# A ring of seven places for turned pairs, and another order of work in the last unit

### What is the reference?

```python
h = jnp.maximum(_layernorm(x, axis=-1), 0.0)
q, k = (h @ Wq.T).reshape(B, N, 12, 32), (h @ Wk.T).reshape(B, N, 12, 32)
v = (h @ Wv.T + bv).reshape(B, N, 12, 32)
a = jnp.einsum('bnhd,bmhd->bhnm', q, k) * 384 ** -0.5 + adj[:, None]
a = jnp.where(jnp.all(a == 0, axis=-1)[..., None], -jnp.inf, a)
a = jnp.nan_to_num(jax.nn.softmax(a, axis=-1))
x = x + jnp.einsum('bhnm,bmhd->bnhd', a, v).reshape(B, N, 384) @ Wo.T + bo
```

### What does the change do?

Four things. (1) `blocks` gets two more places for pairs: odd units write pairs 0 and 1 to places 5 and 6, so that pair 0 waits for the move of two units ago, and pair 2 is the first to wait for that of the unit before. The room comes from the value weights of layer 1, which now take the place of layer 0's key weights. (2) The last unit writes its heads to places that are free (the two free places, the staging tile of the late weights, the adjacency tiles of other graphs); only head 9 waits for the last move. Its last turns go to six banks, among them the four of the scores; order, and division between ScalarE (8 copies) and VectorE (4), are changed. (3) The shares and the third group of heads of the last unit have banks of their own, and the shares go ahead of the product. (4) `project_out` runs the two products with the high half of the heads first, and waits for the low half only after them.

```diff
+FREED = 6
+LAST_ORDER = (0, 1, 2, 3, 4, 5, 6, 11, 7, 8, 9, 10)
+SCALAR_COPIES = (0, 2, 4, 6, 8, 9, 10, 11)
...
-        own_weights = [(0, n) for n in "qkvo"] + [(1, n) for n in "qkv"]
+        own_weights = [(0, n) for n in "qkvo"] + [(1, n) for n in "qk"]
...
+        w_high[1, "v"], w_low[1, "v"] = w_high[0, "k"], w_low[0, "k"]
...
+        PLACE = PAIR * TILES * TILES * HEAD
+        FREE_PLACES = 2
+        blocks = sb("blocks", [P, QUADS, (MOVED // PAIR + FREE_PLACES) * PLACE])
...
+        def place_of(u, pair):
+
+            return pair if u.k % 2 == 0 or pair >= FREE_PLACES else pair + MOVED // PAIR
+
+        def first_place(u):
+
+            return FREE_PLACES if u.k % 2 else 0
...
         def probT_of(head):
+
             if head >= MOVED:
                 return probT[:, head - MOVED, :, :].rearrange("p a b -> p (a b)")
-            return blocks[:, :, :].rearrange("p a b -> p (a b)")[:, head * TILES * N:(head + 1) * TILES * N]
+            if head < QUADS:
+                return blocks[:, head, MOVED // PAIR * PLACE:(MOVED // PAIR + FREE_PLACES) * PLACE]
+            if head < QUADS + 2:
+                return late_staging[:, (head - QUADS) * TILES * N:(head - QUADS + 1) * TILES * N]
+            if head < QUADS + 5:
+                return bias[head - QUADS - 2][:, :, :].rearrange("p a b -> p (a b)")
+            return blocks[:, 0, 0:TILES * N]
...
+        def bank_of_share(u, part):
+
+            if u.k == LAST:
+                return score_bank[3] if part else score_bank[1]
+            return misc_bank[BANK_OF["share"][part]]
+
+        def heads_of(u, part):
+
+
+            if u.k == LAST and part:
+                return score_bank[2][:, 0:N]
+            return values_bank[:, 0:(2 - part) * N]
+
+        def bank_of_last(n):
+
+
+            if n <= FREED:
+                return score_bank[0] if n == FREED else misc_bank[BANK_OF["last"][n % 2]]
+            return misc_bank[1] if n == FREED + 1 else score_bank[(n - FREED - 1) % GROUP]
...
# ScalarE, end of the last unit
-                (exps, 7, 11), (copy_last, 7, 6), (copy_last, 7, 8), (copy_share, 7, 0), (copy_last, 7, 10),
-                (heads_high, 7, 0), (copy_share, 7, 1), (heads_high, 7, 1),
+                (exps, 7, 11), (copy_last, 7, 6), (copy_last, 7, 8), (copy_last, 7, 9), (copy_last, 7, 10), (copy_last, 7, 11), (copy_share, 7, 0),
+                (copy_share, 7, 1), (heads_high, 7, 0), (heads_high, 7, 1),
...
# VectorE, turn_blocks
                 if pair == 0:
-                    if u.k > 0:
-
-                        wait_moved(dve, u.before(1))
-                    else:
-
-                        dve.wait_ge(pool_low_done, 2)
-                n = PAIR * TILES * TILES * HEAD
+                    if u.k > 1:
+
+                        wait_moved(dve, u.before(2))
+                    if u.k == 0:
+
+                        dve.wait_ge(pool_low_done, 1)
+                if pair == FREE_PLACES and u.k > 0:
+
+                    wait_moved(dve, u.before(1))
+                place = place_of(u, pair) * PLACE
...
# VectorE, end of the last unit
-                (negate_scores, 7, 11), (copy_last, 7, 5), (result, 6, 0), (copy_last, 7, 7), (copy_last, 7, 9),
-                (share_last, 7, 0), (result, 6, 1), (share_last, 7, 1), (scale_heads, 7, 0), (copy_last, 7, 11),
-                (heads_low, 7, 0), (scale_heads, 7, 1), (heads_low, 7, 1), (result, 7, 0), (result, 7, 1),
+                (negate_scores, 7, 11), (copy_last, 7, 5), (share_last, 7, 0), (copy_last, 7, 7), (share_last, 7, 1), (result, 6, 0), (scale_heads, 7, 0), (heads_low, 7, 0), (result, 6, 1),
+                (scale_heads, 7, 1), (heads_low, 7, 1), (result, 7, 0), (result, 7, 1),
...
# TensorE, project_out
-                pe.wait_ge(heads_split_done, u.count(PARTS, part + 1))
+                pe.wait_ge(heads_high_done, u.count(PARTS, part + 1))
...
-                for k in range(CH)[part_groups(part)]:
-                    for n, (r, w) in enumerate(((headsT_low, high), (headsT_high, low), (headsT_high, high))):
-                        mm = nc.tensor.matmul(misc_bank[BANK_OF["out"][i]][:, 0:H], r[:, k, where], w[:, k, :],
-                                              start=(k == 0 and n == 0), stop=(k == CH - 1 and n == 2))
+                into = misc_bank[BANK_OF["out"][i]][:, 0:H]
+                groups = range(CH)[part_groups(part)]
+                for k in groups:
+                    for n, w in enumerate((low, high)):
+                        nc.tensor.matmul(into, headsT_high[:, k, where], w[:, k, :], start=(k == 0 and n == 0), stop=False)
+
+                pe.wait_ge(heads_split_done, u.count(PARTS, part + 1))
+                for k in groups:
+                    mm = nc.tensor.matmul(into, headsT_low[:, k, where], high[:, k, :], start=False, stop=(k == CH - 1))
...
# TensorE, end of the last unit
-                (turn_last, 7, 6), (turn_last, 7, 7), (turn_last, 7, 8), (turn_last, 7, 9), (turn_last, 7, 10),
-                (end_out, 6, 1), (weigh_values, 7, 0), (turn_last, 7, 11), (spread_share, 7, 0),
-                (spread_share, 7, 1), (weigh_values, 7, 1), (begin_out, 7, 0), (end_out, 7, 0), (begin_out, 7, 1),
+                (turn_last, 7, 6), (turn_last, 7, 7), (turn_last, 7, 8), (turn_last, 7, 9), (turn_last, 7, 10), (turn_last, 7, 11), (spread_share, 7, 0), (weigh_values, 7, 0), (spread_share, 7, 1), (end_out, 6, 1),
+                (weigh_values, 7, 1), (begin_out, 7, 0), (end_out, 7, 0), (begin_out, 7, 1),
                 (end_out, 7, 1),
```

More of the change, by code:

```diff
@@ L126, in build @@
         probT = sb("probT", [P, TURNED, TILES, N])
-        blocks = sb("blocks", [P, QUADS, MOVED * TILES * TILES * HEAD])
+        PLACE = PAIR * TILES * TILES * HEAD
+        FREE_PLACES = 2
+        blocks = sb("blocks", [P, QUADS, (MOVED // PAIR + FREE_PLACES) * PLACE])
         moved = sb("moved", [P, QUADS, MOVED * TILES * TILES * HEAD])
@@ L243, in probT_of, with copied_last, wait_copied_last @@
                 return probT[:, head - MOVED, :, :].rearrange("p a b -> p (a b)")
-            return blocks[:, :, :].rearrange("p a b -> p (a b)")[:, head * TILES * N:(head + 1) * TILES * N]
+            if head < QUADS:
[5 more added lines that the diff above has]
+            return blocks[:, 0, 0:TILES * N]
+        def copied_last(n):
+            by = int(n not in SCALAR_COPIES)
+            return by, sum(int(m not in SCALAR_COPIES) == by for m in range(n + 1))
+        def wait_copied_last(engine, n):
+            by, count = copied_last(n)
+            engine.wait_ge(last_copied[by], count)
+        def bank_of_share(u, part):
[10 more added lines that the diff above has]
+            return misc_bank[1] if n == FREED + 1 else score_bank[(n - FREED - 1) % GROUP]
         def wait_moved(engine, u):
@@ L342, in move_blocks @@
                     return
+                if u.k == 0:
+                    sync.wait_ge(pool_low_done, 2)
+                places = slice(first_place(u) * PLACE, (first_place(u) + MOVED // PAIR) * PLACE)
                 sync.wait_ge(blocks_done, u.count(MOVED // PAIR, MOVED // PAIR))
@@ L351, in move_blocks @@
                         sync.dma_start(moved[to * HEAD:(to + 1) * HEAD, of, :],
-                                       blocks[of * HEAD:(of + 1) * HEAD, to, :]
+                                       blocks[of * HEAD:(of + 1) * HEAD, to, places]
                                        ).then_inc(blocks_moved[u.k % 2], 16)
@@ L524, in _ @@
             for stage, k, i in (
-                (add_half, 7, 2), (add_half, 7, 3), (add_rest, 7, 1), (add_half, 7, 4), (heads_low, 6, 0),
-                (heads_low, 6, 1), (add_half, 7, 5), (add_output_bias, 7, 0), (add_rest, 7, 2),
+                (add_half, 7, 2), (add_half, 7, 3), (add_rest, 7, 1), (add_output_bias, 7, 0), (add_half, 7, 4),
+                (heads_low, 6, 0), (heads_low, 6, 1), (add_half, 7, 5), (add_rest, 7, 2),
             ):
@@ L556, in late_weights_high @@
                     act.wait_ge(late_loaded, 16 * (u.t + 1))
-                    if name == "o":
+                    if name in "vo":
                         act.wait_ge(qk_ready, CH * B)
@@ L570, in copy_share @@
                 nc.scalar.activation(sharesT[:, groups, :].rearrange("p a n -> p (a n)"),
-                                     misc_bank[BANK_OF["share"][part]][:, 0:(2 - part) * N], ACT.Copy
+                                     bank_of_share(u, part)[:, 0:(2 - part) * N], ACT.Copy
                                      ).then_inc(sharesT_copied, 1)
@@ L611, in copy_probT, with copy_last @@
                                      ).then_inc(probT_copied, 1)
-            def copy_last(u, step):
-                if u.k < LAST or step % 2:
+            def copy_last(u, n):
+                if u.k < LAST or copied_last(n)[0] == 1:
                     return
-                act.wait_ge(last_turned, step + 1)
-                if step < MOVED:
+                act.wait_ge(last_turned, n + 1)
```

(74 more changed lines are left out.)

### Where does the old version spend its time?

How to read it: one execution, slowest core, us unless ns; L and a number is a source line. 1 busy time by engine, 2 the same in 40 slices (tenths; PEclk the granted TensorE clock), 3 DMA queues, 4 the chain that set the end, 5 groups by cost and what they waited for, 6 DMA issues and landing times.

```text
span 232.6 us, 5592 instructions; the slowest of 8 cores (227.3 to 232.6 us)
## 1 busy us (share of the span) xinstructions
PE 195.3 (84%) x1712; PEld 160.9 (69%) x1712; DVE 181.4 (78%) x583; ACT 171.1 (74%) x526; POOL 170.3 (73%) x177
## 2 busy tenths in 40 slices
PE   0396996699899989988999899998999886399865
PEld 0295895696688678876789578876886675267644
DVE  2447699988999699959997899969986998155642
ACT  2716689988899898988888886898798859536240
POOL 1109989879799997998799978896888498608500
PEclk9999798599999999999999999999999999679979
DMA  5998402997389546965489229920993068900101
GB/s 143 250 291 236 109 2 47 228 248 181 103 198 249 125 124 148 256 154 135 100 221 224 50 50 243 238 61 20 237 243 93 3 147 249 281 7 0 49 22 68
DMA packets 18590, 33.93 MB, mean 146 GB/s; under 512 B 3200, under 2 KB 13184, under 8 KB 18560
## 3 DMA queue, kind: packets, MB, share of 16 engines
q1 hardware_dynamic: 18560, 33.57, 55.7%
HBM read 8.13 MB, written 1.57 MB: 42 GB/s over the span
## 4 chain that ended last, share of the span: by engine, by line
PE 23%; DVE 20%; issue 19%; SPq 18%; ACT 10%; DMA 7%; POOL 2%; DVEq 0%; ACTq 0%; POOLq 0%
SPq L351 16%; PE misc_bank L1115 8%; DVE neg L776 7%; DVE blocks L797 7%; DMA moved<-blocks 6%; ACT prob L597 5%; PE misc_bank L1158 5%; PE values_bank L1036 3%; PE misc_bank L1140 3%; DVE headsT L896 2%; PE misc_bank L1006 2%; SPq L305 1%; PE misc_bank L1088 1%; DMA rows<-x 1%; ACT qk L664 1%
## 5 line engine op out<-in xcount | busy, mean ns | idle before, releaser
L597 ACT ACTIVATE prob<-neg,guard 128x256 f32<-128x256 f32 x192 | 95.0, 499 | 3.2 <-DVE blocks L797 2.9
L433 POOL TENSOR_TENSOR half<-neg 128x512 f32<-128x512 f32 x48 | 61.3, 1287 | 14.8 <-DVE guard L776 13.4
L776 DVE CUSTOM_DVE_ANT_0 neg<-score_bank,bias 128x256 f32<-128x256 f32 x192 | 70.1, 413 | 0.7 <-PE score_bank L977 0.5
L797 DVE STREAM_TRANSPOSE blocks<-prob 128x1024 f32<-128x1024 f32 x35 | 41.8, 1223 | 12.7 <-DMA moved<-blocks 12.7
L597 ACT ACTIVATION_READ_ACCUMULATOR prob<-neg,guard 128x1 f32 x192 | 36.6, 191 | 0.0
L442 POOL TENSOR_TENSOR half<-half 128x512 f32<-128x512 f32 x24 | 31.0, 1291 | 0.7
L977 PE MATMUL score_bank<-qk 32*128 32x256 f32 (+1 forms) x408 | 28.2, 315 | 3.2 <-DVE guard L776 3.2
L1036 PE MATMUL values_bank<-moved,values 128*32 128x256 f32 x280 | 22.6, 411 | 9.7 <-DMA moved<-blocks 6.0
L977 PEld LDWEIGHTS score_bank<-qk 32*128 32x128 f32 (+1 forms) x408 | 20.3, 186 | 10.7 <-DVE guard L776 4.5
L1036 PEld LDWEIGHTS values_bank<-moved,values 128*32 128x32 f32 x280 | 9.6, 116 | 18.2 <-DMA moved<-blocks 7.5
L470 POOL TENSOR_TENSOR headsT_low<-headsT,headsT_high 128x512 fp32r<-128x512 f32 (+1 forms) x14 | 14.2, 1017 | 10.3 <-ACT headsT_high L674 10.3
(11 more groups left out here) (106 smaller groups left out, 553.6 us busy)
## 6 DMA issues: line engine op xcount, KB each, us to landing
moved<-blocks SPq DMA_DIRECT2D x112, 160.0 KB, 3.2
qk<-qk SPq DMA_DIRECT2D x28, 128.0 KB, 2.4
qk<-qk SPq DMA_DIRECT2D x28, 64.0 KB, 2.1
rows<-x SPq DMA_DIRECT2D x4, 384.0 KB, 10.3
out<-rows SPq DMA_DIRECT2D x8, 192.0 KB, 2.5
bias<-adj SPq DMA_DIRECT2D x4, 256.0 KB, 11.1
late_staging<-w0q SPq DMA_DIRECT2D x3, 192.0 KB, 5.5
blocks<-w0v SPq DMA_DIRECT2D x1, 576.0 KB, 10.2
```

The lines of the kernel that those rows point to most:

```text
L433: nc.gpsimd.tensor_tensor(half[:, step % GROUP:step % GROUP + PAIR, :, :], n[:, :, :, 0:N // 2], n[:, :, :, N // 2:N], ALU.add).then_inc(h ...
L597: nc.scalar.activation(prob[:, (u.k * HEADS + step) % PROB, q, :], neg[:, step % NEG, q, :], ACT.Exp, scale=-1.0, bias=guard[u.k % 2][:, g ...
L776: nc.vector.tensor_tensor_reduce(out=neg[:, step % NEG, q, :], in0=score_bank[step % GROUP][:, q * N:(q + 1) * N], in1=bias[u.t][:, q, :], ...
L797: nc.vector.transpose(blocks[:, :, pair * n:(pair + 1) * n].rearrange("p a (b i) -> p b a i", i=HEAD), prob[:, at:at + PAIR, :, :].rearran ...
```

### How fast was the old version?

| | before |
|---|---|
| time, median of 3 runs | 233.23 us (231.96 to 234.85) |
| the profiled execution: its time, and the span of its slowest core | 234.43 us, 232.6 us |
| TensorE busy in the span | 195.3 us (84%) |
| VectorE busy | 181.4 us (78%) |
| ScalarE busy | 171.1 us (74%) |
| GpSimd busy | 170.3 us (73%) |
| the chain that ended last: SyncE's issues of the 16 transfers (L351) | 16% of the span |
| the same: flight of the transfers, moved<-blocks | 6% of the span |
| VectorE's idle time before L797 (pair turning), ended by moved<-blocks | 12.7 us in 6 waits |

### Faster or slower?

The kernel now needs 5.8% less time.

The kernel after takes 219.36 us (median of 4 runs, 218.72 to 220.19) beside 232.59 us for the kernel before on the same chip: a ratio of 0.942 (95% interval 0.934 to 0.950), some 13 us less. The span of the slowest core in the profiled execution falls from 232.6 to 217.4 us.

What follows compares the result with a forecast made beforehand. The prediction took the move of the turned pairs to close a loop of about 24.5 us, with TensorE limiting the gain. Sum: 233.2 - 9.5 (loop) - 2 (last unit) = 221.7 us; predicted 222 us, range 217 to 228.

Steps and rivals of the forecast that it cites:

- a closed loop: Second graph to seventh unit: period about 24.5 us, closed by the move (13.9 us) after the turning of pairs (10.7 us).
- The size of the loop's gain: Loop of the units: about 1.6 us saved in each of six units, 9.5 us in all.
- Where the gain stops: Loop of the units: TensorE, busy 22.57 of 24.5 us, was expected to stop the gain at 22.8 to 23 us.
- Where the next wait would be: Scaling of the heads on VectorE: waits next, after running some 2.3 us earlier; loop of 13.9 + 8.5 = 22.4 us.
- The end of the last unit: Last unit's turns, shares and products: about 2 us from banks and shares, up to 0.7 us from product order.
- Own banks and shares ahead: Last unit: own banks and shares ahead of the product should save about 2 us.
- the product order: Output products: high ones ahead of the low ones should save up to 0.7 us.
- The copies that no longer wait: Copies for the last unit: freed from the move, but TensorE's order still waits there; nothing counted.

### Why was the prediction right, and where a term was off?

The prediction was 222 us, 217 to 228; 219.36 us were measured. Point by point:

**What bounds the kernel: right.** The prediction had a closed loop: turn pairs 0 to 4, move them by sixteen transfers, and only then turn pair 0 of the next unit into the same tile. The main cause of the measured gain is that pair 0 no longer waits for the move. With the two free places added alone to the kernel before, it took 223.7 us (ratio 0.957); with pair 0 made to wait again in the kernel after and all else kept, it took 229.1 us and VectorE's 11.5 us of waiting were back. The two parts multiply to 0.957 x 0.981 = 0.939, and the whole change has 0.942.

**The size of the loop's gain: right to a few tenths, in part by luck.** It was to be 1.6 us in each of six units, 9.5 us; from the first turn to the product behind the last move it is 9.3 us (8.6 + 0.7). On one core that was compared before and after (core 0) the five periods between pair 0 of unit 1 and pair 0 of unit 6 fall from a mean of 24.1 to 22.6 us, 7.9 us in all; the interval from unit 0 to unit 1, which before had a wait of 0.97 us for the move, stays at 23.3 us, with TensorE's clock at 0.85 in it. So it was five units and the way to the last move, not six units of the same gain.

**Where the gain stops: right in size, open in cause.** The prediction let TensorE stop it at a period of 22.8 to 23 us, because TensorE was busy 22.57 us in a unit. The periods are 21.9 to 23.0 us. The first of them, 21.89 us, is the one in which VectorE draws ahead: it holds 194 of TensorE's products, and VectorE is busy for 21.80 us of it. The other four, with 208 or 209 products, have a mean of 22.75 us, and TensorE is busy for 22.2 to 22.3 us of each. That TensorE sets them is likely but not shown: when it was relieved of some 2 us of products in a unit, most periods at full clock took 21.9 us, but each of those followed a period at a lower clock, and the only one that followed another at full clock took 22.9 us. What failed is the use of TensorE's busy time as a floor: a unit shows 22.6 us before (210 products) and 22.2 after (208 or 209), and the last two periods, of 22.47 us, lie below the floor of 22.57. Part of this is probably overlap, as the records of products that follow closely begin 0.12 us apart and are 0.28 us long. The Trainium skill, page "Trainium Kernel Development and Optimization", section Performance Expectations, calls matmul busy time a bad metric for the distance to the limit because matmuls are pipelined; the trace agrees, with these 0.4 us.

**Where the next wait would be: not reached.** VectorE was to run ahead of the move by up to 2.3 us and then meet the scaling of the heads, which would leave a loop of 22.4 us (22.3 by the prediction's own 13.9, 10.7 and 2.3). It does run ahead: from the second period on, pair 0 starts 1.9 to 2.4 us before TensorE's product that takes up the move (98.02 and 99.92 us), where before the two started together (104.39 and 104.34 us). Its waits for the move are 0.0 us. But in the five periods on the slowest core VectorE never waits for the product that the scaling reads, and TensorE waits for the move once, for 0.4 us: the move no longer closes the loop. With only one pair allowed ahead, 223.2 us were measured, and three quarters of the loop's gain.

**The end of the last unit: the mis-sized term.** Own banks and shares ahead were to save 2 us, the product order up to 0.7 us, of which the sum counted none. The end became 3.6 us shorter (29.4 to 25.8 us), or 3.1 us with pair 0 made to wait again (26.3 us). With the twelve turns put back on two banks, and VectorE's addition for the unit before ahead of the shares again, it was 1.4 us longer; with the low half first again, 0.5 us. What is left, some 1.7 us, was not taken apart by a run; the trace shows where it lies. From the product of the first two groups to that of the third, 5.1 us passed before (218.66 to 223.78 on the slowest core), with the twelfth turn, its copy, the shares and the scaling in between; after, it is 2.75 us (206.37 to 209.12), and both lengths are the same on all eight cores to 0.02 us. Before, the third product waited last for the copy of the twelfth turn, which VectorE made behind the scaling, and the scaling waited for the shares:

```profile
222.34 0.69 DVE L896 TENSOR_TENSOR headsT<-values_bank,sharesT 128x512 f32<-128x512 f32 x1 [1.50 <-ACT sharesT L570]
222.95 0.68 DVE L869 COPY probT<-misc_bank 128x512 f32<-128x512 f32 x1
...
223.78 0.64 PE L1036 MATMUL values_bank<-blocks,values 128*32 128x256 f32 x2 [0.97 <-DVE probT L869]
```

After, no wait stands ahead of it:

```profile
209.12 0.40 PE L1105 MATMUL score_bank<-bias,values 128*32 128x256 f32 x1
```

So the 2 us were put on turns and shares together, and this one stretch alone gave 2.4.

TensorE's clock has a part in the end too. The product of the last move took 3.64 us on all eight cores before and on three after; on these three the end is 26.1 to 26.6 us, some 3 us less than before and not 3.6. And before, three cores, the slowest among them, ran the stretch from the third product on at a granted clock of 0.76 to 0.81, in 8.8 to 9.1 us, the other five in 7.7 to 7.9; after, it is 8.2 to 8.3 us on all eight. The prediction had no term for the clock.

**The copies that no longer wait: counted at nothing, not tried alone.** As the prediction said, TensorE's order still puts the previous unit's product at the move; on the slowest core it waits 2.5 us for it.

In short, the mechanism was right and the loop's share came out right, in part by luck; the wait foreseen behind it was not reached, the floor of TensorE was taken from the wrong number, and the end was worth 1.6 us more than counted, which is most of the 2.6 us between forecast and measurement.

### What carries over to other kernels?

Here a transfer closed the loop, and the period of 24.5 us was the transfer (13.9 us) plus the turning that stood behind its wait (10.7 us), not the busy time of any engine. Moving the wait down the same engine's order by two of five writes, with space for just those two, took out 1.5 us of each 24.1 us period; the first of the two was worth three times the second. Such a gain can run into the busy time of the engines, so look at what is second before paying for more space: here VectorE was then busy for 21.8 of 21.9 us in one period, and TensorE for 22.2 of 22.5 to 23.0 us in the four others.

### What did the runs show that was not expected?

Taking work from TensorE made the kernel slower. Without 18 of its products per unit, some 2 us, it took 223.3 and 226.5 us in place of 219.4. On core 0 of its profile, TensorE is idle twice for 1.5 us close together, the granted clock then falls to 0.50, and the unit takes 24.8 to 26.1 us; units at full clock there run in 21.9 us. In the kernel after the clock stays at 1.00 through the same five units. That the two waits alone make the clock fall was not tried. The Trainium skill, page "TensorE: Matmul & The Clock Gate", section The HAM clock gate, says that the clock has two states, half and full, and that activity is what releases the throttle; the trace of core 0 agrees, with 0.50 in the stretch that followed the two waits. On four other cores of the same execution the granted clock was a steady 0.81 between 88 and 170 us, which is neither of the two.

The clock also differs between the cores at the start of the last unit's end. On core 7 of the kernel after the product of the last move ran at full clock, in 1.93 us, and the end took 24.3 us; on the other seven it took 3.28 to 3.64 us, and the end 25.7 to 26.6 us. The wait ahead of it was no shorter there (1.59 us, against 1.1 to 2.5 us). Why this core kept its clock was not tried.
